# Attention: the maximum of all 16 heads as a contraction row of q

## What was changed

The negated maxima of a batch, 128 queries by 16 heads and now float32, are transposed by one TensorE instruction (`turn_max`) into free columns of the PSUM bank `av`. VectorE scales them by 1/32768 to float16 (`shrink`), and SyncE writes them with one DMA (`max_row`) as one more contraction row of `q_st`, whose partner in `k_st` holds 32768. The two identity matmuls of each pair of heads in `scores_t` go. `scores_t` is done in two halves, banks 0 and 1 at the end of one step, banks 2 and 3 in the next; `weigh`, `divide`, `turn_o` and `project_o` move one step back. `weigh` waits for `shrink` of the batch two ahead, since both use `av`. On SyncE the placing of q and k goes to steps 1 and 2 of a group. VectorE does `add_x` and the statistics at the end of a step, and the copy of the statistics once a group. Outside attention, one clearing of semaphores moves from the start of the function `shared` to that of `prepare`.

```diff
-    ROWS = KROWS + 1 if masked else KROWS
+    SCORE = KROWS + 1 if masked else KROWS
+    ROWS = SCORE + 1
...
-        neg_mx = a.sb("neg_mx", [P, 2, H], BF16)
+        neg_mx = a.sb("neg_mx", [P, 2, H], F32)
+        rows = a.sb("rows", [H, 2, S], F16)
...
-        st6, agg = a.sb("st6", [P, 2, 6], F32), a.sb("agg", [P, 2, 2], F32)
+        st6, agg = a.sb("st6", [P, 2, 6], F32), a.sb("agg", [P, GB, 2], F32)
...
-                def place(gr):
+                def place_q(gr):
                     h, par = gr
...
+
+                def place_k(gr):
+                    h, par = gr
                     keep(gr, 1)
...
+                def max_row(gr, bi):
+
+                    h, par = gr
+                    n = GB * (2 * h + par) + bi
+                    hold(sp, mx_done, n + 1, k.held[0])
+                    sp.dma_start(q_st[par][ROWS - 1:ROWS, :, :, :, bi * S:(bi + 1) * S]
+                                 .rearrange("r c q o n -> r (c q o) n"), rows[:, bi % 2, :])\
+                        .then_inc(row_in[bi % 2], 16)
...
                 def project(gr):
                     if masked:
                         load_ctx(gr)
-                    place(gr)
+                    sp.wait_ge(consts, 2)
+                    place_q(gr)
+                    place_k(gr)
+                    if masked:
+                        load_ctx((0, 1))
                 def both(nxt, cur, prev, after):
-                    if nxt is not None:
-                        project(nxt)
+                    for s in range(GB):
+                        staged(max_row, cur, prev, s, 1)
+                        if nxt is not None and s == 1:
+                            place_q(nxt)
+                        if nxt is not None and s == 2:
+                            place_k(nxt)
+                        if masked and after is not None and s == 3:
+                            load_ctx(after)
...
                         for j in range(1, 4):
-                            staged(low_probs, cur, prev, s, 1, j)
-                            if j == 1 and s == 0 and masked and nxt is not None:
-                                ctx_low(nxt)
+                            staged(low_probs, cur, prev, s, 2, j)
+                        if s == 0 and masked and nxt is not None:
+                            ctx_low(nxt)
...
-                                                  q_st[par][:, c, quad, odd, bi * S:(bi + 1) * S],
-                                                  k_st[par][:, c, quad, bi * S:(bi + 1) * S], start=True, stop=True)
+                                                  q_st[par][0:SCORE, c, quad, odd, bi * S:(bi + 1) * S],
+                                                  k_st[par][0:SCORE, c, quad, bi * S:(bi + 1) * S],
+                                                  start=True, stop=True)
...
                     if banks[0] == 0:
-                        pe.wait_ge(s_max, 4 * n + 4)
+                        pe.wait_ge(row_in[bi % 2], 16 * (2 * (2 * h + par) + bi // 2 + 1))
...
                         for pair in range(2):
                             c, quad, _ = head(4 * j + 2 * pair)
-                            nc.tensor.matmul(out[:, pair * 2 * S:(pair + 1) * 2 * S],
-                                             k_st[par][:, c, quad, bi * S:(bi + 1) * S],
-                                             q_st[par][:, c, quad, :, bi * S:(bi + 1) * S],
-                                             start=pair == 0, stop=False, skip_group_check=True)
-
-                            for odd in range(2):
-                                i = 2 * pair + odd
-                                mm = nc.tensor.matmul(out[:, i * S:(i + 1) * S],
-                                                      neg_mx[:, n_par(bi), 4 * j + i:4 * j + i + 1].to_broadcast([P, P]),
-                                                      k.ident_bf[:], start=False, stop=True, skip_group_check=True)
+                            mm = nc.tensor.matmul(out[:, pair * 2 * S:(pair + 1) * 2 * S],
+                                                  k_st[par][:, c, quad, bi * S:(bi + 1) * S],
+                                                  q_st[par][:, c, quad, :, bi * S:(bi + 1) * S],
+                                                  start=True, stop=True)
                         mm.then_inc(st_full, 1)
...
                     wait_pos(pe, o_done, n)
+                    pe.wait_ge(mx_done, min(n + 3, B) if isinstance(n, int) else n + 3)
                     for j in range(4):
...
+                def turn_max(gr, bi):
+                    h, par = gr
+                    n = GB * (2 * h + par) + bi
+                    pe.wait_ge(s_max, 4 * n + 4)
+                    wait_pos(pe, o_done, n - 2)
+                    nc.tensor.transpose(av[0:H, 3 * S:4 * S], neg_mx[:, bi % 2, :], k.ident[:])\
+                        .then_inc(mx_full, 1)
...
                 def both(nxt, cur, prev, after):
                     for s in range(GB):
                         staged(scores, cur, prev, s, 0, (0, 1))
-                        staged(scores_t, cur, prev, s, 1, (0, 1))
-                        staged(turn_o, cur, prev, s, 3)
-                        staged(weigh, cur, prev, s, 2)
+                        staged(turn_max, cur, prev, s, 1)
+                        staged(scores_t, cur, prev, s, 2, (2, 3))
+                        staged(turn_o, cur, prev, s, 4)
                         if s == 0 and nxt is not None:
                             turn_x(nxt)
+                        staged(weigh, cur, prev, s, 3)
                         staged(scores, cur, prev, s, 0, (2, 3))
                         if s > 0:
                             project_step(nxt, s)
-                        staged(scores_t, cur, prev, s, 1, (2, 3))
+                        staged(project_o, cur, prev, s, 4)
+                        staged(scores_t, cur, prev, s, 1, (0, 1))
                         if s == 0:
                             project_step(nxt, s)
-                        staged(project_o, cur, prev, s, 3)
-
+
...
                 def both(nxt, cur, prev, after):
                     for s in range(GB):
-                        staged(exponentials, cur, prev, s, 1, (0, 1))
-                        staged(turned, cur, prev, s, 3)
+                        staged(exponentials, cur, prev, s, 2, (2, 3))
+                        staged(turned, cur, prev, s, 4)
                         if s > 0:
                             project_step(nxt, s)
                         elif nxt is not None:
                             x_hi(nxt)
-                        staged(exponentials, cur, prev, s, 1, (2, 3))
+                        staged(exponentials, cur, prev, s, 1, (0, 1))
                         if s == 0:
                             project_step(nxt, s)
...
             def _(dve):
+                for i in range(2):
+                    nc.vector.memset(k_st[i][KROWS:ROWS], MAX_K).then_inc(consts, 1)
                 row_rstd(nc, dve, k, v_eps, tmp, step, root)
...
+                def shrink(gr, bi):
+
+                    h, par = gr
+                    n = GB * (2 * h + par) + bi
+                    dve.wait_ge(mx_full, n + 1)
+                    nc.vector.tensor_scalar(rows[:, bi % 2, :], av[0:H, 3 * S:4 * S], 1.0 / MAX_K, None,
+                                            ALU.mult).then_inc(mx_done, 1)
...
                         nc.vector.bn_stats(st6[:, bi % 2, :], k.x[:, n, :]).then_inc(six, 1)
                     elif part == 1:
                         hold(dve, six, n + 1, k.held[1])
-                        nc.vector.bn_aggr(agg[:, bi % 2, :], st6[:, bi % 2, :]).then_inc(stat_done, 1)
-                    else:
+                        nc.vector.bn_aggr(agg[:, bi, :], st6[:, bi % 2, :]).then_inc(stat_done, 1)
+                    elif bi == GB - 1:
                         dve.wait_ge(stat_done, n + 1)
-                        nc.vector.tensor_scalar(k.stats[:, n, :], agg[:, bi % 2, :], 1.0, None, ALU.mult)
+                        nc.vector.tensor_scalar(k.stats[:, bass.ds(GB * (2 * h + par), GB), :], agg[:], 1.0, None, ALU.mult)
...
                 def both(nxt, cur, prev, after):
                     for s in range(GB):
-                        staged(add_x, cur, prev, s, 4)
                         staged(maxima, cur, prev, s, 0, (0, 1))
-                        staged(stats, cur, prev, s, 4, 0)
-                        staged(low_probs, cur, prev, s, 1, 0)
-                        staged(stats, cur, prev, s, 4, 1)
-                        staged(low_turned, cur, prev, s, 3)
+                        staged(shrink, cur, prev, s, 1)
+                        staged(low_probs, cur, prev, s, 2, 0)
+                        staged(low_turned, cur, prev, s, 4)
                         if s == 0 and nxt is not None:
                             x_lo(nxt)
                         staged(maxima, cur, prev, s, 0, (2, 3))
-                        staged(stats, cur, prev, s, 4, 2)
```

(20 more changed lines are left out.)

## The program it belongs to

```python
Q, K, V = split_heads(query @ Wq.T), split_heads(key @ Wk.T), split_heads(value @ Wv.T)  # 16 heads of 16
scores = jnp.einsum('bhqd,bhkd->bhqk', Q, K) / 4
attn = jax.nn.softmax(scores, axis=-1)       # layer 0 has a padding mask
x = x + jnp.tanh(g) * (merge(jnp.einsum('bhqk,bhkd->bhqd', attn, V)) @ Wo.T + bo)
```

## Baseline

| | before |
|---|---|
| median of 3 runs | 1541.98 us (1540.22 to 1543.38) |
| the profiled execution, and its span | 1544.36 us, 1542.6 us |
| PE busy | 1344.6 us (87%) |
| DVE busy | 971.0 us (63%) |
| ACT busy | 947.4 us (61%) |
| POOL busy | 631.9 us (41%) |
| mean granted TensorE clock | 0.934 |

### Profiler output for the unedited kernel

How to read it: one execution, slowest core, us unless ns; L and a number is a source line. 1 busy time by engine, 2 the same in 40 slices (tenths; PEclk the granted TensorE clock), 3 DMA queues, 4 the chain that set the end, 5 groups by cost and what they waited for, 6 DMA issues and landing times. The chain is left out here.

```text
span 1542.6 us, 40372 instructions
## 1 busy us (share of the span) xinstructions
PE 1344.6 (87%) x14068; PEld 1077.4 (70%) x14068; DVE 971.0 (63%) x2216; ACT 947.4 (61%) x1899; POOL 631.9 (41%) x480
## 2 busy tenths in 40 slices
PE   0489899977999956989999569999799999999997
PEld 0277778865666634777778446666588888888886
DVE  8278788976666744877889875555344444444443
ACT  2276677745777733666678356666466666666664
POOL 6255666521555541655556307710022222323222
PEclk9899999966999977999999579999899999999998
DMA  7445453303500005433342129976787778878782
GB/s 219 96 97 100 102 118 84 71 1 113 159 0 0 0 7 110 91 71 70 70 97 44 55 84 316 311 251 201 256 245 216 239 225 236 236 232 239 218 247 69
DMA packets 125910, 215.78 MB, mean 140 GB/s; under 512 B 17060, under 2 KB 106854, under 8 KB 113767
## 3 DMA queue, kind: packets, MB, share of 16 engines
q1 hardware_dynamic: 110240, 197.28, 44.2%
q0 software_dynamic: 14304, 16.93, 5.8%
q10 hardware_dynamic: 1256, 0.03, 0.1%
HBM read 149.14 MB, written 66.89 MB: 140 GB/s over the span
## 5 line engine op out<-in xcount | busy, mean ns | idle before, releaser
L413 POOL TENSOR_TENSOR att_p_lo<-att_p_f,att_p_hi 128x512 f16<-128x512 f32 x192 | 223.9, 1185 | 222.1 <-ACT att_p_hi L652 222.1
L1572 POOL DMA_INDIRECT out<-exp_y,exp_dest x78 | 120.9, 1550 | 330.5 <-issue 292.9
L1653 ACT ACTIVATE exp_h_f<-exp_hid,exp_b 128x256 f32<-128x256 f32 x312 | 148.1, 475 | 161.2 <-PE exp_hid L264 129.4
L1702 DVE TENSOR_TENSOR exp_h_lo<-exp_h_f,exp_h_hi 128x256 f16<-128x256 f32 x312 | 129.7, 426 | 166.3 <-ACT exp_h_hi L1655 166.3
L718 DVE TENSOR_REDUCE att_neg_mx<-att_score 128x4 bf16<-128x512 f32 x256 | 163.9, 682 | 40.9 <-PE att_score L498 40.9
L651 ACT ACTIVATE att_p_f<-att_score_t 128x512 f32<-128x512 f32 x256 | 154.5, 603 | 30.4 <-PE att_score_t L520 29.8
L262 PE MATMUL exp_hid<-exp_xt_hi,exp_w 128*128 128x256 f16 x624 | 171.1, 274 | 1.9 <-DMA exp_w<-w_split 1.9
L263 PE MATMUL exp_hid<-exp_xt_lo,exp_w 128*128 128x256 f16 x624 | 171.1, 274 | 0.0
L262 PE MATMUL exp_out<-exp_w,exp_h_hi 128*128 128x256 f16 x624 | 170.7, 274 | 0.3 <-DVE exp_h_lo L1702 0.2
L264 PE MATMUL exp_hid<-exp_xt_hi,exp_w 128*128 128x256 f16 x624 | 171.0, 274 | 0.0
L264 PE MATMUL exp_out<-exp_w,exp_h_lo 128*128 128x256 f16 x624 | 170.4, 273 | 0.0
(11 more groups left out here) (266 smaller groups left out, 3963.4 us busy)
## 6 DMA issues: line engine op xcount, KB each, us to landing
exp_w<-w_split SPq DMA_DIRECT2D x78, 1024.0 KB, 5.2
qk<-att_qk SPq DMA_DIRECT2D x32, 512.0 KB, 5.1
disp_raw<-L_w SPq DMA_DIRECT2D x16, 1024.0 KB, 8.9
w_split<-disp_cut SPq DMA_DIRECT2D x16, 1024.0 KB, 5.2
early_q_st<-qk SPq DMA_DIRECT2D x96, 128.0 KB, 4.3
att_k_st<-qk SPq DMA_DIRECT2D x48, 256.0 KB, 4.1
sorted<-ffn_blank SPq DMA_DIRECT2D x1, 10140.0 KB, 33.8
exp_xg<-sorted SPq DMA_DIRECT2D x39, 260.0 KB, 3.7
```

The lines of the kernel that those rows point to most:

```text
L413: nc.gpsimd.tensor_tensor(p_lo[:, bi % 2, j, :], p_f[:, j, :], p_hi[:, bi % 2, j, :], ALU.subtract).then_inc(plo_done[1], 1)
L1653: nc.scalar.activation(h_f[:, f % SLOTS, :], hid[f % SLOTS][:, 0:TILE], ACT.Gelu_apprx_tanh, bias=b1[par][:, f:f + 1])
```

## Measured

The edit cost 5.7% of the run time.

| | before | after |
|---|---|---|
| median | 1542.68 us (1540.22 to 1545.20) | 1628.82 us (1623.93 to 1638.45) |
| ratio | 1 | 1.0566, 95% interval 1.0508 to 1.0623 |
| span of the profiled execution | 1542.6 us | 1622.2 us |

The account below looks back on a forecast made before the run. It saw TensorE busy 110.8 of 120 us, and after the change a loop through shrink setting the batch time. 1542 - 27 (loop) + 8 (SyncE) + 4 (drains and starts) = 1527 us, range 1503 to 1556 us.

Parts of the forecast that it names:

- The gain: TensorE in score_t: dropping the identity products saves 0.11 us times 8 pairs, 0.9 us a batch; 0.7 us net after the transpose.
- The loop: Product with V waits for shrink, behind VectorE's maxima, add_x and statistics: about 7.7 us a batch, -27 us over 54 steady batches.
- The clock: TensorE's granted clock, 0.96 in the 120 us window, might fall if TensorE waits more; no size given.
- SyncE: +8 us: Two of four maximum rows leave SyncE behind q's store and loads, late for score_t at step end: 0.5 us a group.
- Drains and starts: +4 us: Each of two drains gets one more stage and a row's DMA in every step, each start two more memsets: +4 us.
- The strongest way to the other side: Loop and row's DMA add up each step: 8.4 us a batch, not 7.7, ending near 1560 us; slower by over 0.2%: 0.26.

## Looking back

### Why the prediction was wrong

The prediction was 1527 us, 15 us faster; measured were 1629 us, 86 us slower and beyond the upper end of the range, 1556 us. The main cause is the wait of TensorE's product with V for `shrink`, the small VectorE multiply of the transposed maxima, which stood in VectorE's order behind add_x, the statistics and two maxima. With `shrink` put ahead of the two maxima, and nothing else changed, the kernel took 1582.9 us: 46 of the 86 us came back. With the whole chain of the row left out it took 1573.1 us. Most of the other 40 us lie elsewhere: in the trace with `shrink` first the stretches from the first to the last maximum of the two layers (the bodies) are within 4 us of before's, and the starts and tails around them are 33 us longer.

**The gain: 0.9 us of TensorE a batch go.** This is the first step that failed. The products did take 0.11 us a pair, but TensorE's busy time was not what they were worth. Leaving them out of the kernel before, with nothing in their place, gave 1540.95 against 1541.69 us, ratio 0.9997 (0.9978 to 1.0016). TensorE was busy 92% of the steady part, and yet the freed time turned into waits for ScalarE's exponentials (1.4 to 5.5 us in 140 us), GpSimd's low parts (4.7 to 6.6 us) and VectorE's low part of x (1.1 to 3.1 us), and part of it into a lower clock (0.96 to 0.93 there). The products' 58 us in 64 batches, of which the sum kept 27, were worth nothing in the old order. What they would be worth in an order made for it is not shown: with the row left out of the kernel after, the bodies are 6 us shorter than before's.

The Trainium skill says in "Perfetto Trace Analysis", section "Identifying the Most-Contended Engine", that TensorE's busy share is not a good measure of how near it is to its limit, and under "Optimization Strategy" that one should look for the gaps on that engine and for what ends them. This case agrees: the gaps named the next limits, the 92% did not.

**The loop: about 7.7 us on average, 0.5 us less than before, -27 us.** The prediction saw that the product with V would wait for `shrink`, and `shrink` for VectorE's work ahead of it; that mechanism was right. Its size failed, and with it the sign: the bodies got 46.5 us longer. In layer 0 a batch took 8.5 us (66 maxima in 140 us) instead of 8.2, in layer 1 9.3 us (60 maxima) instead of 8.5. For the two steps with projections of q and k the estimate of 8 to 9 us held in layer 0 (8.4 and 8.6 us between two products with V). For the two with V it said 6.8 us, and 9.1 and 7.7 us were measured. Two things were not in it. add_x stands on VectorE behind the low part of v, which itself waits for ScalarE (1.67 us in one of these steps). And the time between two such products was taken at full clock, while the trace shows TensorE at 1.2 GHz (0.50 of full speed) from 199.7 to 203.0 us; before it score_t had waited 1.07 us for exponentials and the product with V, which started at 198.4 us, 0.3 us for `shrink`. From one start of the scores to the next that step took 8.9 us, the following one, with the same work and at 2.4 GHz, 7.5 us. With `shrink` first the same lengths of time held 67 and 72 maxima, 8.4 and 7.8 us a batch. In layer 1 a step of 10.0 us between two products with V began with a wait of 1.78 us for `shrink` and was at the lower level from 753 to 756 us. The two windows (the clock is the third value from the right), and the product with V of the step in layer 1:

```profile
199.70:203.00 3.30, 3.30 (x24) 2.58 (x22) 2.30 (x5) 0.00 (x0) 1.67 (x2) 0.50 1.09 203
753.00:756.00 3.00, 3.00 (x37) 1.90 (x35) 2.24 (x6) 0.00 (x0) 2.92 (x2) 0.50 0.53 176
```

```profile
752.21 0.18 PE L566 MATMUL att_av<-early_v_hi,att_p_hi 128*128 128x17 f16 x1 [1.78 <-DVE att_rows L762]
```

**The clock** was named as a risk without a size. In the bodies of the two layers it was granted at 0.96 and 0.96 before and at 0.93 and 0.88 after. As the clock has two levels, full and half, that means 39 us at the lower one before and 102 us after. At the 1.4 us that the 3.3 us of the step above cost, the 63 us more are an estimate of 27 us, more than half of the 46.5. With `shrink` first it was 0.92 and 0.95, 64 us at the lower level: of the 42.5 us that the bodies gave back, some 16 are the clock's by the same estimate, all of them in layer 1. In layer 0 the wait for `shrink` went and the clock didn't rise (0.91 against 0.94 in 130 to 270 us). A second pair of traces gives the same price: with only the two memsets moved, the body of layer 0 took 270.7 instead of 259.0 us, at 0.88 instead of 0.93, with no longer wait for `shrink`; that is 11.7 us for 29 us more at the lower level. No run held the clock fixed, so its share stays an estimate. The Trainium skill, "TensorE: Matmul & The Clock Gate", section "HAM oscillation — how this bites in real kernels", puts the penalty at half of the time spent throttled; by that rule the 63 us would cost an estimated 31 us, and the step agrees (1.4 us for 3.3, or 1.6 with the 0.2 us that the following step waited longer for `shrink`), while the pair of bodies lies below it (11.7 us for 29).

**SyncE: +8 us.** The size was near, the mechanism was not as told. Score_t waited 5.9 us in the whole run for the row's DMA. But in two of three groups looked at the row that stands behind the loads of q left SyncE 0.1 us after `shrink` had ended (in the third 1.0 us after); what was long was its way to landing, 4.4 to 4.7 us in the three, against 1.6 to 2.1 us for the five other rows between 181 and 224 us. The wait for `shrink` covered part of this: with `shrink` first the wait for the row's DMA grew from 1.9 to 6.8 us in 140 us.

**Drains and starts: +4 us.** Measured were 34. The starts cost 6.6 and 6.8 us, since two memsets of 1 or 2 partitions by 4096 elements stood ahead of the reciprocal standard deviation and so ahead of everything; the sum had next to nothing for them. Moving them behind it gave back 6.6 us of the 13.4 in the trace, since TensorE still waits for both of them ahead of its first work; the kernel's time, 1625.1 against 1628.8 us, changed by less than its runs differ (1617 to 1629 and 1624 to 1638 us). The tails, from the last maximum to the last add_x, cost 9.3 and 11.0 us. They stay that long with the row left out (22.3 and 23.2 us), so they belong to the staging and not to the row. With banks 2 and 3 of score_t moved behind the product with V besides, they are 15.7 and 18.6 us: some 11 of the 20 us belong to where the second half of score_t stands, and the rest, one more stage among it, was not taken apart. ScalarE's rows from the tail of layer 0 after the change show it idle 13 of 23 us:

```profile
340.87 0.60 ACT L684 ACTIVATE att_p_f<-att_score_t 128x512 f32<-128x512 f32 x1 [3.14 <-PE att_score_t L541]
...
347.83 0.60 ACT L684 ACTIVATE att_p_f<-att_score_t 128x512 f32<-128x512 f32 x1 [2.65 <-PE att_score_t L541]
...
355.69 0.38 ACT L692 ACTIVATE att_ot_hi<-att_ow 128x256 f16<-128x256 f32 x1 [3.56 <-PE att_ow L581]
359.79 0.38 ACT L692 ACTIVATE att_ot_hi<-att_ow 128x256 f16<-128x256 f32 x1 [3.72 <-PE att_ow L581]
```

**The strongest way to the other side: near 1560 us.** It named the loop and the row's DMA as adding up to 8.4 us a batch, and lay beyond the range's own end of 1556 us. The loop was it, and in layer 0 its 8.4 us were near the 8.5 measured. But 1560 us left out the 9.3 us of layer 1 and the 34 us of tails and starts.

Put together from the traces, whose executions are 80 us apart: 46.5 us in the bodies (with the row left out they are 6 us shorter than before's in sum, so the row costs 53 us there, and all the rest of the change gains 6), 20 us in the tails, 13 us in the starts.

The second suspect fell. After the change TensorE waits 55.5 us for ScalarE's exponentials ahead of score_t, more than for `shrink`. But these waits only covered the other: with banks 2 and 3 of score_t moved behind the product with V they vanished in the steady part, the wait for `shrink` grew from 6.7 to 24.2 us in 140 us, and the kernel took 1704.9 us.

### What to carry to other kernels

Before counting the time of removed work as a gain, leave it out of the old kernel and time that, or read which wait would end last once it is gone: at 92% busy it was worth nothing here, in the old order. A small instruction on another engine that a busy engine waits for belongs at the front of that engine's order; its place behind two maxima cost 46 us, and all else of the row's chain 10 us (1582.9 against 1573.1 us). The largest wait of a trace need not be the cause, since it can cover another one; only a run that removes it tells. A longer pipeline is paid again in every drain (9.3 and 11.0 us here, where a stage was added and score_t was split), and constants that are written ahead of a chain, or waited for at its head, are paid in every start. The granted clock belongs in the account, and in more than one stretch: here it fell from 0.96 to 0.88 in the body of layer 1 and came back to 0.95 with `shrink` first, and did not come back in layer 0.

### What the runs showed of the hardware

- A memset of 2 partitions by 4096 float16 values took as long as one of 96 partitions by 4096 words: each row reads 3.47 us, and two in a row start 4.28 us apart (38.88 and 43.16 us), with 0.80 us put down to "issue" in between. The real price is the distance of the starts. The Trainium skill, "VectorE: DVE Perf Modes", section "Zero memsets can be issued as uint32 (trn2)", says that a memset takes one cycle an element whatever its type; with the 0.96 GHz of its section "Specifications" that is an estimate of 4.27 us for 4096, and the trace agrees with the distance, not with the row.
- The copies of two statistics that cost 0.55 us each on average before (9.4 us for 17) took 0.17 us for four times as many values once a group (0.7 us for 4). That GpSimd held the slow ones up was not tested.
- Executions of one kernel differ in time as their granted clock does: of the kernel after, 1623.9 and 1624.9 us at a mean of 0.908, 1632.8 us at 0.903, 1638.5 us at 0.898.
- A row of 4 KB within on-chip memory took 1.6 to 5.8 us from issue to landing in 130 to 270 us, median 3.2 us; it shares its queue with the loads of q and k.
- The wait for `shrink` can't simply be dropped: the transposed maxima and the product with V share a PSUM bank. The Trainium skill, "PSUM — Partial Sum Buffer", section "PSUM bank collisions raise a hardware error", says that a matmul's write and VectorE's access to the same bank and quadrant at once raise an error; no run here shows one.
